# A graph layer on one core: twelve quads by rows of x, and other orders and PSUM places for the last couples

### Which function is being tuned?

```python
h = jnp.maximum(_layernorm(x, axis=-1), 0.0)            # x: 12500 x 64
e = jnp.concatenate([h[src], h[dst]], axis=1)           # 200000 edges, dst sorted
m = jax.nn.relu(e @ W1 + b1) @ W2 + b2                  # W1: 128 x 128, W2: 128 x 64
s = jax.ops.segment_sum(m, dst, num_segments=12500)
cnt = jax.ops.segment_sum(ones, dst, num_segments=12500)
out = x + s / jnp.maximum(cnt, 1.0)[:, None]
```

### Which lines change?

RAW goes from 10 to 12, and the staging place of `p_table`'s rows moves to just below the raw rows. The last couple's comparisons cover only the chunks that it has. VectorE reads the first nodes of eight quads into registers at the top of the iteration. TensorE sums the edges of the last two couples ahead of the product with W2. The last block and the last means get PSUM places of their own.

```diff
...
 QT = -(-QUADS // 128)
-RAW, RAW_A = 10, 6
+RAW, RAW_A = 12, 6
 SLOTS, RING = 36, 26
...
         slots = g[:, :, :].rearrange("p k c -> p (k c)")
-        P_AT, UNIT_COLS = RAW * 512, 2 * UNIT * HID
+        UNIT_COLS = 2 * UNIT * HID
         HT_AT = SLOTS * 512 - PAIRS * NP
         RAW_AT = HT_AT - 4 * RAW * FEAT
+        P_AT = RAW_AT - STAGES * UNIT_COLS
         HT_SLOT, RAW_SLOT = HT_AT // 512, RAW_AT // 512
...
         o = bank[7][0:NP, WIN:WIN + BT * (FEAT + 1)].rearrange("p (t f) -> p t f", t=BT)
+        o_last = bank[5][0:NP, WIN:WIN + BT * (FEAT + 1)].rearrange("p (t f) -> p t f", t=BT)
         v_bank = bank[6][0:FEAT + 1, 0:2 * WIN]
+        v_last = bank[4][0:FEAT + 1, 0:2 * WIN]
         columns_p = bank[7][:, 0:WIN]
...
 
+        def o_of(i):
+            return o_last if i == BATCHES - 1 else o
+
+        def v_of(k):
+            return v_last if k == len(BLOCKS) - 1 else v_bank
+
         def fars_to(m):
...
                 act.wait_ge(raw_p_psum, n + 1)
+                if n == P_AT // 512:
+                    for k in range(STAGES):
+                        act.wait_ge(p_out[k], all_out(k))
                 nc.scalar.copy(g[:, n, :], bank[6 + n % 2][:, :]).then_inc(raw_p_done, 1)
...
                 act.wait_ge(u_psum, m - 1)
-                for c in range(8):
+                for c in range(chunks_in(m)):
                     last = nc.scalar.activation(member[:, m % 2, c, :], columns[:, :], ACT.Abs,
...
                 act.wait_ge(far_done, fars_to(m + 1))
-                to = member[:, m % 2, :, :]
+                to = member[:, m % 2, 0:chunks_in(m), :]
                 nc.scalar.activation(to, to, ACT.Relu, bias=1.0, scale=-1.0)
...
                     v = sums[:, bass.ds(firsts[(GROUPS[i][0] - Q0) % 8], WIN)]
-                    nc.vector.tensor_tensor(v, v, v_bank[:, WIN * j:WIN * (j + 1)], ALU.add).then_inc(v_done, 1)
+                    nc.vector.tensor_tensor(v, v, v_of(k)[:, WIN * j:WIN * (j + 1)], ALU.add).then_inc(v_done, 1)
 
...
                     dve.wait_ge(mean_done, i - 1)
-                nc.vector.tensor_scalar(most[:, k, :], o[:, :, FEAT], 1.0, None, ALU.max).then_inc(most_done, 1)
+                nc.vector.tensor_scalar(most[:, k, :], o_of(i)[:, :, FEAT], 1.0, None, ALU.max).then_inc(most_done, 1)
                 dve.wait_ge(most_done, i + 1)
...
                     t = BT * b + j
-                    last = nc.vector.scalar_tensor_tensor(xs[:, t, :], o[:, j, 0:FEAT], inverse[:, k, j:j + 1],
+                    last = nc.vector.scalar_tensor_tensor(xs[:, t, :], o_of(i)[:, j, 0:FEAT], inverse[:, k, j:j + 1],
                                                           xs[:, t, :], ALU.mult, ALU.add)
...
                 for m in range(COUPLES + 4):
+                    if 2 <= m < COUPLES + 2 and (m - 2) % 4 == 0:
+                        firsts = first_nodes(dve, Q0 + 2 * (m - 2))
                     if m + 1 < min(SPREAD_FROM, COUPLES):
...
                     if 2 <= m < COUPLES + 2:
-                        if (m - 2) % 4 == 0:
-                            firsts = first_nodes(dve, Q0 + 2 * (m - 2))
                         k = BLOCK[m - 2]
...
 
-            def turn_counts(parts, at):
+            def turn_counts(v, parts, at):
                 for j in parts:
-                    nc.tensor.matmul(v_bank[FEAT:FEAT + 1, at:at + WIN], count[:, j % COUNTS:j % COUNTS + 1], ident[:, :],
+                    nc.tensor.matmul(v[FEAT:FEAT + 1, at:at + WIN], count[:, j % COUNTS:j % COUNTS + 1], ident[:, :],
                                      start=j == parts[0], stop=j == parts[-1])
...
             def times_w2(k):
-                if k:
+                if k and k < len(BLOCKS) - 1:
                     pe.wait_ge(v_done, groups_to(k))
...
                     parts = [parts_to(m) + p for m in range(COUPLES) for p, of in enumerate(PARTS[m]) if of == i]
-                    turn_counts(parts, WIN * j)
+                    turn_counts(v_of(k), parts, WIN * j)
                 w = WIN * len(BLOCKS[k])
                 pe.wait_ge(u_copied, k + 1)
-                nc.tensor.matmul(v_bank[0:FEAT, 0:w], w2[:, :], sums_u[:, k % 2, 0:w],
+                nc.tensor.matmul(v_of(k)[0:FEAT, 0:w], w2[:, :], sums_u[:, k % 2, 0:w],
                                  start=True, stop=True).then_inc(v_psum, 1)
...
                 b = ORDER[i]
-                if i:
+                if 0 < i < BATCHES - 1:
                     pe.wait_ge(mean_done, i)
...
                     first = 2 * NP * (t // 2) + t % 2
-                    last = nc.tensor.matmul(o[:, j, :], sums[:, first:first + 2 * NP - 1:2], fold[:, :],
+                    last = nc.tensor.matmul(o_of(i)[:, j, :], sums[:, first:first + 2 * NP - 1:2], fold[:, :],
                                             start=True, stop=True)
...
                 for m in range(COUPLES + 3):
+                    if m - 1 in (COUPLES - 2, COUPLES - 1):
+                        sum_edges(m - 1)
                     if 2 <= m < COUPLES + 2 and m - 2 == BLOCK_END[BLOCK[m - 2]]:
                         times_w2(BLOCK[m - 2])
-                    if 1 <= m <= COUPLES:
+                    if 1 <= m < COUPLES - 1:
                         sum_edges(m - 1)
```

More of the change, by code:

```diff
@@ L1487, in window_general @@
                     pe.wait_ge(counted, m)
-                    turn_counts(range(1), 0)
+                    turn_counts(v_bank, range(1), 0)
                     pe.wait_ge(u_moved, m)
```

### What did one profiled run look like?

One profiled execution on the slowest core, in us unless ns is written; L12 is line 12 of the kernel. 1 busy time (PEld: TensorE's weight loads), 2 busy tenths in 40 slices (PEclk: granted clock), 3 DMA queues, 4 the chain that ended last, 5 costly groups with the idle time before them and its releaser, 6 DMA issues.

```text
span 2622.9 us, 25273 instructions
## 1 busy us (share of the span) xinstructions
PE 1342.1 (51%) x7515; PEld 1092.7 (42%) x7516; DVE 1447.4 (55%) x2820; ACT 1242.0 (47%) x2500; POOL 1382.9 (53%) x1468
## 2 busy tenths in 40 slices
PE   1645565565655554344444454454554455454566
PEld 1534444454444443344333344343443443343354
DVE  4545334343332756567665766566666566666542
ACT  1213464564542545455544554454554454554444
POOL 5344565645656455544555535555455455455543
PEclk6866677776777667768776777677677776777667
DMA  5532121222213656556565656556566566566551
GB/s 99 169 100 79 59 73 57 73 64 61 74 57 104 205 154 187 187 160 200 171 197 160 190 184 200 167 177 195 163 200 191 171 188 202 157 182 177 154 153 55
DMA packets 242150, 379.95 MB, mean 145 GB/s; under 512 B 43147, under 2 KB 115485, under 8 KB 242009
## 3 DMA queue, kind: packets, MB, share of 16 engines
q1 hardware_dynamic: 194757, 283.66, 35.1%
q0 software_dynamic: 46688, 94.40, 13.3%
q10 hardware_dynamic: 564, 0.23, 0.1%
HBM read 360.00 MB, written 18.13 MB: 144 GB/s over the span
## 4 chain that ended last, share of the span: by engine, by line
another core or an unknown queue 43%; ACT 27%; PE 11%; DVE 11%; issue 7%; DVEq 0%
ACT work L774 9%; ACT work L767 5%; PE z L1350 4%; DVE g L1128 4%; ACT work L779 4%; ACT work L759 4%; ACT g L783 4%; PE bank L1363 3%; PE z L1406 1%; DVE g L1068 1%; DVE g L1120 1%; ACT sums_u L789 1%; DVE work L1050 1%; DVE rows_b L907 1%
## 5 line engine op out<-in xcount | busy, mean ns | idle before, releaser
L645 POOL DMA_INDIRECT g<-p_table,src_e x1419 | 1343.7, 947 | 1203.2 <-PE bank L1363 716.8
L1128 DVE SCALAR_TENSOR_TENSOR g<-z,norms,g 128x1024 bf16<-128x1024 f32 (+1 forms) x767 | 885.4, 1214 | 30.2 <-remote 14.9
L1363 PE MATMUL bank<-work,g 128*128 128x128 f32 x2918 | 522.0, 340 | 121.4 <-issue 117.8
L1363 PEld LDWEIGHTS bank<-work,g 128*128 128x128 f32 x2918 | 472.3, 247 | 194.3 <-issue 193.0
L1068 DVE TENSOR_TENSOR g<-z,g 128x1024 f32<-128x1024 f32 x183 | 222.5, 1216 | 588.3 <-remote 559.8
L789 ACT COPY sums_u<-bank 128x128 f32<-128x128 f32 (+1 forms) x158 | 44.0, 279 | 870.1 <-remote 849.8
L783 ACT ACTIVATE g<-g 128x1024 f32<-128x1024 f32 x183 | 190.7, 1042 | 325.1 <-DVE g L1068 318.0
L774 ACT ACTIVATE work<-columns,rel_e 128x128 f32<-128x128 f32 x1048 | 320.3, 390 | 0.0
L1350 PE MATMUL z<-work 128*128 128x128 f32 x1478 | 226.7, 311 | 145.2 <-issue 68.2
L1350 PE MATMUL z<-w,work 128*128 128x128 f32 x1440 | 222.2, 309 | 140.9 <-issue 83.0
L1350 PEld LDWEIGHTS z<-work 128*128 128x128 f32 x1478 | 206.9, 221 | 160.4 <-issue 108.6
(11 more groups left out here) (143 smaller groups left out, 979.6 us busy)
## 6 DMA issues: line engine op xcount, KB each, us to landing
g<-tally_table SPq DMA_DIRECT2D x708, 256.0 KB
rel_q<-rel_table SPq DMA_DIRECT2D x46, 512.0 KB
rows_b<-rel_table SPq DMA_DIRECT2D x46, 512.0 KB
g<-p_table,src_e POOLq DMA_INDIRECT x1419
g<-tally_table SPq DMA_DIRECT2D x59, 128.0 KB
work<-q_table SPq DMA_DIRECT2D x97, 64.0 KB
w<-q_table SPq DMA_DIRECT2D x96, 64.0 KB
g<-p_table SPq DMA_DIRECT2D x12, 512.0 KB
```

The costliest lines, as they stand in the source:

```text
L645: nc.gpsimd.indirect_dma_start(out=g[:, slot(n), j * HID:(j + 1) * HID], out_offset=None, in_=p_table, in_offset=bass.IndirectOffsetOnAxis ...
L1128: nc.vector.scalar_tensor_tensor(product[i % BUFFERS][:, 0:w], turned[:, 0:w], minus_q[:, d:d + 1], tally_row[i % BUFFERS][:, 0:w], ALU.ma ...
L1363: last = nc.tensor.matmul(u_bank[k % 2][:, at:at + WIN], g[:, slot(n), HID * c:HID * (c + 1)], member[:, m % 2, 4 * (n % 2) + c, :], start ...
```

### How long did it take before?

| | before |
|---|---|
| median of three runs | 2629.17 us |
| the profiled execution, own time | 2624.74 us |
| its span | 2622.9 us |
| TensorE busy | 1342.1 us, 51% |
| VectorE busy | 1447.4 us, 55% |
| ScalarE busy | 1242.0 us, 47% |
| GpSimd busy | 1382.9 us, 53% |
| mean granted TensorE clock | 0.727 |

### Did it help?

About level: a run takes 0.21% more time than it did.

The changed kernel takes 2635.21 us (median of 29 runs, 2620.91 to 2643.52), the kernel before 2629.00 us (29 runs, 2620.22 to 2638.69). The ratio is 1.0021, with a 95% interval of 1.0011 to 1.0031: slower by 6.2 us as the medians go, by 2.9 to 8.2 us as the interval goes.

A forecast was written before the change was run, and what follows sets the result against it. The prediction took the loop's pace as GpSimd's gather burst plus its wait for TensorE's sums, unchanged. Start 4.5 us and tail about 4 us gave 2629 less 8.5, 2620.5 us, range 2604 to 2635 us.

The forecast's parts named there:

- A time within 0.5% of the kernel before: Whole kernel: the outcome given chance 0.58, against 0.31 for faster and 0.11 for slower by over 0.5%.
- the start: Ahead of the loop's first gather: 10 us of gathers saved, a wait grown by 5.5 us, leaving 4.5 us gained.
- the eight gathers of x that the change adds: Start, before the first gather from the table: they fit into GpSimd's wait of 45.44 us before 98.85 us.
- the eight that were counted as saved: Start, gathers from the table: of 64, 56 are left ahead of the loop, 8 saved, 10 us.
- the second wait: Start, GpSimd waiting until the raw quads are turned: 24.28 us before, growing by an estimated 5.5 us.
- 36 instead of 32 gathers: Start, between the wait for the turned raw quads and the loop: 36 gathers stand there, 20 ahead of that wait.
- The tail: End of the loop, last couple and means: shorter comparisons, earlier sums and no wait for means make about 4 us.
- The shorter comparison: ScalarE, last couple: three chunks instead of eight, compared in 2.44 us and finished in 1.06 us, comes down by 2.1 us.
- the last turn and means: Tail: the last means no longer wait 1.74 us for those before them.
- the moved register loads: Loop, VectorE: hidden in GpSimd's bursts; if not, 46 loads at half a microsecond, 23 us more, about 2643 us.

### Why was the prediction wrong?

The forecast was 2620.5 us, 8.5 us less than before; measured were 6.2 us more. A time within 0.5% of the kernel before was held the most likely, and that came out, but by luck: the start moved the other way than foreseen.

The main cause: the eight gathers of x that the change adds were counted as free, since GpSimd waits 45 us at that place. This step failed. They cost 9.6 us: the first gather from the table went at 108.43 us instead of 98.85. Once GpSimd has issued some eleven gathers in a row, the other engines nearly stand still until the burst is over, and the stored table comes later by about as much as the added gathers take. Eight such gathers added to the kernel before, with nothing to do with their rows, moved the first gather from the table to 109.45 us. With the twelve quads alone the loop's first gather went at 235.43 us, with all parts of the change but these at 228.79 us, and the first of these kernels took 6.7 us more (3.4 to 10.6 us when the runs are resampled). This is how it looks on VectorE in the changed kernel, in the first burst and after it (start us, us, engine, line, operation, count, idle time before it and what ended it):

```profile
36.24 0.23 DVE L903 BATCH_NORM_STATS2 norms<-xs 125x6 f32<-125x64 f32 x1 [1.16 <-issue]
37.64 0.23 DVE L903 BATCH_NORM_STATS2 norms<-xs 125x6 f32<-125x64 f32 x1 [1.17 <-issue]
39.07 0.23 DVE L903 BATCH_NORM_STATS2 norms<-xs 125x6 f32<-125x64 f32 x1 [1.20 <-issue]
...
74.20 3.14 DVE L903 BATCH_NORM_STATS2 norms<-xs 125x6 f32<-125x64 f32 x24
```

One statistic of 125 x 64 takes 0.23 us, and during the burst they come 0.7 to 2.1 us apart, here 1.4, with nothing that the trace shows to wait for ("issue"); behind the burst, 24 of them take 3.14 us in all. The first such gap of VectorE is at 17.26 us, with the twelfth gather of the burst. TensorE's next turn of normalised tiles came only when the gathers had ended at about 63 us, and in the kernel before, where they ended at about 53 us, at 57.75 us. The first row is of the changed kernel, the second of the kernel before:

```profile
67.82 1.09 PE L1249 MATMUL z<-ident,rows_b 125*128 125x125 f32 x4 [43.85 <-remote]
57.75 1.09 PE L1237 MATMUL z<-ident,rows_b 125*128 125x125 f32 x4 [37.79 <-remote]
```

The same by stretches of the changed kernel, the first within a burst, the second between two; after start, end and length come each engine's busy us and number of instructions, then the granted clock, the DMA share and GB/s:

```profile
core 0: us, PE busy (x) PEld busy (x) DVE busy (x) ACT busy (x) POOL busy (x), PEclk, DMA share, GB/s
30.00:62.00 32.00, 0.00 (x0) 0.00 (x0) 5.23 (x23) 0.31 (x1) 24.35 (x26) 1.00 0.18 43
70.00:98.00 28.00, 22.15 (x107) 17.85 (x106) 26.95 (x148) 14.16 (x27) 0.00 (x0) 0.94 0.46 134
```

In 32 us of burst VectorE did 23 instructions and TensorE no matmul, in 28 us between bursts 148 and 107. TensorE had nothing to do until VectorE's rows came, so it is VectorE's trickle that sets the pace here. The DMA engines were busy for 0.18 of the first stretch and 0.46 of the second, so it isn't that the data filled them. What holds the engines up, the runs don't show. In both kernels GpSimd issues 104 gathers ahead of the loop (40 of x and 64 of the table; 48 and 56), so the eight that were counted as saved had only moved.

Point by point. That 20 instead of 32 gathers stand ahead of the second wait, the one for the turned rows of x, was right: that burst takes 25 us instead of 40, and the wait behind it grew from 24.28 to 31.24 us, 7.0 us where 5.5 were foreseen. This gives back 8.4 of the 9.6 us.

That 36 instead of 32 gathers stand behind it was priced at the 5 us that they take; the stretch to the loop grew by 7.8 us. In the changed kernel the tables of edges (for each edge its place in the window of targets) wait for the burst's end. TensorE and VectorE had these rows:

```profile
184.13 1.56 PE L1332 MATMUL bank<-ident,worst 128*1 128x128 f32 x8
...
209.76 0.68 DVE L1037 CAST real<-bank 1x512 int32<-1x512 f32 x1 [26.15 <-issue]
...
211.68 1.11 PE L1241 MATMUL z<-ident,acc 128*128 128x128 f32 x4 [25.31 <-issue]
...
217.68 2.00 DVE L1045 TENSOR_TENSOR rel_e<-z,base 128x512 f32<-128x512 f32 x2 [0.28 <-PE z L1241]
```

What the cast at 209.76 us needs was there when the matmuls of 184.13 us had ended, some 24 us before. With four gathers moved out of that burst and behind the next wait, the loop started at 230.00 us instead of 235.56. In the kernel before more got through the burst. From 186 to 204 us, within the bursts of both kernels, it had 8 matmuls and 5 instructions of VectorE (second row) against 4 and none after the change (first row):

```profile
core 0: us, PE busy (x) PEld busy (x) DVE busy (x) ACT busy (x) POOL busy (x), PEclk, DMA share, GB/s
186.00:204.00 18.00, 0.36 (x4) 0.17 (x2) 0.00 (x0) 0.00 (x0) 13.60 (x15) 0.57 0.27 80
186.00:204.00 18.00, 2.23 (x8) 1.43 (x8) 3.22 (x5) 0.00 (x0) 13.73 (x15) 0.50 0.36 118
```

How much gets through a burst is therefore not fixed, and why it was less after the change was not found.

The tail was foreseen at 4 us and measured 1 us. The shorter comparison came as foreseen, 2.0 us, and the last turn and means take 1.1 us less, but putting the last edges' sums ahead moved the product of the block before behind them, and that costs 2.1 us. The prediction had summed the removed waits and not gone through TensorE's new order.

The forecast that the moved register loads hide in the bursts held, or at least they cost nothing that shows: with everything but the twelve quads, the kernel took 0.9987 (0.9975 to 1.0000) of the time before. And the loop itself, from its first gather to the first one of its 85th and last burst, took 2360.2 us before and 2362.6 us after in the profiled executions; from one profiled execution to another the loop differs by more than this (2303.7 to 2324.1 us among the six kernels of the experiments).

So the start costs 9.0 us and the tail returns 1.0 us, 8.0 us, and the medians differ by 6.2 us. Set against the forecast, the added gathers cost 9.6 us instead of nothing, the burst and wait ahead of the turned rows gave 8.4 us instead of 9.5, the stretch to the loop cost 7.8 us instead of 5, and the tail gave 1.0 us instead of 4. What stays open is whether the loop systematically gives some of a late start back. In the two profiles the lag was 5.7 us at GpSimd's 25th burst and 11.3 us at the last; and with eight useless gathers, where the loop began 13.1 us late, the time grew only by 0 to 8.0 us.

### What carries over to other kernels?

An engine's idle time is free only if what is put there takes nothing from the others. Before moving work into such a gap, look in the trace at what the other engines do while that engine does the same kind of work: 0.23 us instructions that come 1.40 us apart without a cause are the sign. In this kernel each gather more in a long burst pushed the start back by about its own 1.25 us, while four gathers by themselves behind a later wait cost next to nothing. So before gathers are added, ask how long the burst is that they join. And when an order on an in-order engine is changed, what is pushed back must be summed with what is brought forward: here 2.1 of 3.0 us gained at the tail went that way.

### What did the runs show of the hardware?

During a long burst of indirect gathers of 128 rows, each 0.94 us long with 0.30 us between them, VectorE, TensorE and ScalarE slow down or stop, and get going again about 3 us after the last gather has ended. The first gathers of a burst run beside engines at full pace. In the middle of the loop before the change, the burst of 16 gathers from 1497.87 us on has ScalarE's last instruction at 1505.91 us, with the seventh gather, and VectorE's last at 1510.41 us, with the eleventh; the last gather ended at 1517.59 us, and ScalarE and VectorE went on at 1520.65 and 1520.81 us. Over the loop's bursts in that profile ScalarE's longest pause began at a median of 8.7 us and VectorE's at 12.4 us after the first gather, and they ended 3.1 and 3.2 us after the last. What comes in between starts 0.7 or 1.4 us after its forerunner for the most part, so VectorE's statistics at 33.44, 34.15, 34.85, 36.24 and 37.64 us of the changed kernel and TensorE's matmuls at 1515.67 and 1516.38 us before the change, though the profile shows no semaphore for many of them. The Trainium skill, page "Runtime: NRT & Kernel Launch", section "Instruction fetch mechanics", says that each sequencer refills its instructions in blocks through a DMA queue of its own, which is mostly hidden. Whether it is this refill that the gathers hold up no run here shows; one block is 256 instructions by that page, and what these traces show is a trickle of single ones. The Trainium skill, page "SBUF — State Buffer", section "SBUF: two separate sides", warns that VectorE's operations in a two-port mode keep GpSimd from writing the descriptors of the DMAs that it issues. In this case's bursts it is the other way round: GpSimd kept its pace of 1.25 us a gather, and it was VectorE, TensorE and ScalarE that stood.

The granted clock of TensorE was 1.00 from 14 to 54 us of the changed kernel (2.4 GHz). Before the change it was 0.61 there, with 0.50 from 30 us on (1.2 GHz). The clock can't explain the late start: the kernel with the higher one is the later, and TensorE had next to nothing to do there.
